# Shared expert split by its inner size around the routed blocks, and a float32 quarter in the experts' first layers

**Trace summary.** How to read it: one execution, slowest core, us unless ns; L and a number is a source line. 1 busy time by engine, 2 the same in 40 slices (tenths; PEclk the granted TensorE clock), 3 DMA queues, 4 the chain that set the end, 5 groups by cost and what they waited for, 6 DMA issues and landing times.

```text
span 891.6 us, 16642 instructions; the slowest of 8 cores (855.6 to 891.6 us)
## 1 busy us (share of the span) xinstructions
PE 719.4 (81%) x6036; PEld 429.0 (48%) x6036; DVE 392.6 (44%) x762; ACT 247.9 (28%) x507; POOL 217.9 (24%) x254
## 2 busy tenths in 40 slices
PE   0468899999899999995369669859979978679973
PEld 0233333335455444442258458647867867553331
DVE  3865734437555576321013313413424333324877
ACT  1567413344441412120113113202322322210000
POOL 0360000000020400000524324414534444214531
PEclk9969999999999999998579989978999999989997
DMA  8999999999999999998996999995595697966998
GB/s 262 235 151 103 108 120 107 108 111 118 141 139 160 134 119 130 111 110 102 271 234 210 290 198 260 276 252 119 169 276 141 212 247 230 264 146 225 325 331 298
DMA packets 46910, 168.09 MB, mean 189 GB/s; under 512 B 15033, under 2 KB 15161, under 8 KB 42096
## 3 DMA queue, kind: packets, MB, share of 16 engines
q0 software_dynamic: 31936, 119.63, 75.7%
q1 hardware_dynamic: 10224, 32.73, 10.2%
q10 hardware_dynamic: 4672, 14.68, 4.9%
HBM read 324.56 MB, written 70.78 MB: 443 GB/s over the span
## 4 chain that ended last, share of the span: by engine, by line
PE 46%; DMA 29%; DVE 8%; issue 6%; another core or an unknown queue 6%; ACT 3%; POOL 1%; DVEq 0%; SPq 0%; ACTq 0%; POOLq 0%
DMA fmA<-w,hbuf 9%; DMA warena<-w,hbuf 7%; PE psA L525 6%; DMA warena<-w_bf,hbuf 6%; PE psB L525 6%; DMA fmA<-y_dr,hbuf 5%; PE psG L525 4%; PE psE L544 2%; PE psF L673 2%; DMA xres<-x_in 2%; PE psD L538 2%; PE psF L537 2%; PE psC L537 2%; PE psH L538 2%
## 5 line engine op out<-in xcount | busy, mean ns | idle before, releaser
L525 PE MATMUL psB<-hbuf,warena 128*128 128x128 bf16 x992 | 62.9, 223 | 7.7 <-DMA warena<-w_bf,hbuf 6.3
L525 PEld LDWEIGHTS psB<-hbuf,warena 128*128 128x128 bf16 x992 | 59.4, 100 | 12.9 <-issue 11.1
L544 PE MATMUL psE<-idbf,stage 128*128 128x128 bf16 x304 | 27.0, 240 | 41.4 <-DVE stage L1103 31.0
L525 PE MATMUL psG<-hbuf,fmA 128*128 128x128 bf16 x512 | 36.9, 239 | 26.7 <-DMA fmA<-w_bf,hbuf 26.7
L396 POOL DMA_DIRECT2D warena<-sw x2 | 1.1, 548 | 226.0 <-PE psE L544 226.0
L525 PE MATMUL psA<-hbuf,warena 128*128 128x128 bf16 x512 | 37.6, 241 | 20.2 <-DMA warena<-w_bf,hbuf 20.2
L1028 ACT COPY hbuf<-psE 128x1024 bf16<-128x1024 bf16 x47 | 48.3, 1027 | 13.3 <-PE psE L544 13.3
L525 PEld LDWEIGHTS psG<-hbuf,fmA 128*128 128x128 bf16 x512 | 34.9, 108 | 31.5 <-issue 29.1
L421 POOL DMA_INDIRECT warena<-w_bf,hbuf x31 | 30.7, 989 | 75.1 <-DMA w_bf<-w 48.8
L415 POOL DMA_INDIRECT stage<-ln_dr,hbuf x24 | 24.1, 1006 | 101.4 <-DVE hbuf L1410 56.2
L525 PEld LDWEIGHTS psA<-hbuf,warena 128*128 128x128 bf16 x512 | 35.7, 110 | 26.1 <-issue 24.2
(11 more groups left out here) (383 smaller groups left out, 1730.9 us busy)
## 6 DMA issues: line engine op xcount, KB each, us to landing
w_bf<-w POOLq DMA_DIRECT2D x64, 512.0 KB, 94.9
y_dr<-hbuf SPq DMA_DIRECT2D x16, 512.0 KB
y_dr<-pPT SPq DMA_DIRECT2D x16, 512.0 KB
out<-xres ACTq DMA_DIRECT2D x16, 512.0 KB
y_dr<-scr SPq DMA_DIRECT2D x15, 512.0 KB
warena<-sw POOLq DMA_DIRECT2D x3, 2048.0 KB, 26.3
xres<-x_in ACTq DMA_DIRECT2D x4, 1024.0 KB, 15.5
xres<-x_in SPq DMA_DIRECT2D x4, 1024.0 KB, 24.7
```

Of the source, the lines that this page charges most:

```text
L525: m = e.matmul(ps, l, r, start=first and i == 0, stop=final and i == n - 1)
L544: m = e.transpose(o, i, iden[b:b + p, b:b + p])
```

**Timings so far.**

| what | value |
|---|---|
| time, median of 3 | 896.33 us (894.48 to 898.74) |
| profiled execution, its own time | 893.22 us |
| its span on the slowest core | 891.6 us |
| spans of all cores | 855.6 to 891.6 us |
| TensorE matmul busy | 719.4 us (81%) |
| VectorE / ScalarE / GpSimd busy | 392.6 / 247.9 / 217.9 us |
| GpSimd's DMA queue (q0) | 119.63 MB, 75.7% of the 16 DMA engines' span |

**Computes.**

```python
x = x + attention(layernorm(x))        # 8 x 2048 x 1024
xf = layernorm(x)
logits = xf @ gate_w.T                 # 16 experts
_, topk_idx = top_k(logits + expert_bias, 2)
gatew = ...                            # sigmoid scores of the two, normalized
for e in range(16):                    # inner size 512
    h = silu(xf @ w1[e].T + b1[e]) * (xf @ w3[e].T + b3[e])
    y = y + gatew[:, e:e+1] * (h @ w2[e].T + b2[e])
hs = silu(xf @ sw1.T + sb1) * (xf @ sw3.T + sb3)      # shared expert, inner size 1024
out = x + y + hs @ sw2.T + sb2
```

**Modification.** The hidden layer and the output of the shared expert are split by the inner size. Half 0 (hidden and output) runs ahead of the routed blocks, and its output is added to the residual there; half 1 (hidden, then output) runs after the last block. Of each expert's w1 and w3, 6144 of 8192 columns are cast ahead to bf16; the other 2048 stay float32 and are cast by the gather. The buffers of lane 1 move to another arena, so that its first gather need not wait for the end of the shared hidden layer. In the tail the gathered rows are added while half 1's hidden layer is computed.

```diff
+AHEAD, AHEAD_DMAS = 6144, 3
-    "w13": [NE * 128, 8192], "w2": [NE * 128, 4096],
+    "w13a": [NE * 128, AHEAD], "w13b": [NE * 128, 8192 - AHEAD], "w2": [NE * 128, 4096],
...
-    W13 = [warena[:, 8192:16384], fmA[:, 0:8192], warena[:, 0:8192]]
-    W2 = [warena[:, 16384:20480], fmA[:, 8192:12288], fmA[:, 12288:16384]]
+    W13 = [warena[:, 8192:16384], fmB[:, 8192:16384], warena[:, 0:8192]]
+    W2 = [warena[:, 16384:20480], fmB[:, 0:4096], fmB[:, 4096:8192]]
+    SW13 = [warena[:, 8192:16384], warena[:, 0:8192]]
+    SW2 = [warena[:, 0:4096], fmB[:, 4096:8192]]
+    SHID = [fmB[:, 0:8192], warena[:, 8192:16384]]
...
         def cast_ahead(x):
-            for q in range(4):
-                e.dma_start(out=w13_bf[x * 128:(x + 1) * 128, q * 2048:(q + 1) * 2048],
-                            in_=W["w13"][x * 128:(x + 1) * 128, q * 2048:(q + 1) * 2048]
+            for c0 in range(0, AHEAD, AHEAD // AHEAD_DMAS):
+                c1 = c0 + AHEAD // AHEAD_DMAS
+                e.dma_start(out=w13_bf[x * 128:(x + 1) * 128, c0:c1], in_=W["w13a"][x * 128:(x + 1) * 128, c0:c1]
                             ).then_inc(landed("ahead"), 16)
...
-            e.indirect_dma_start(out=W13[lane], out_offset=None, in_=w13_bf,
+            e.indirect_dma_start(out=W13[lane][:, 0:AHEAD], out_offset=None, in_=w13_bf,
+                                 in_offset=bass.IndirectOffsetOnAxis(ap=widx[:, b:b + 1], axis=0),
+                                 bounds_check=lim, oob_is_err=False).then_inc(landed(f"w13_{lane}"), 16)
+            e.indirect_dma_start(out=W13[lane][:, AHEAD:8192], out_offset=None, in_=W["w13b"],
...
         gather_hidden(0)
         gather_output(0)
+        gather_hidden(1)
...
-        e.wait_ge(*pe.of("sh3", 1, 1, 3))
-        gather_hidden(1)
-        e.wait_ge(*pe.of("sh3", 1, 2, 3))
+        e.wait_ge(*pe.of("so", 0, NTT - 1))
         gather_output(1)
-        e.wait_ge(*pe.of("sh3", 1, 3, 3))
         gather_hidden(2)
         gather_output(2)
...
             if s == NBLK - 3:
                 e.wait_ge(*pe.of("bh", s, 1))
-                e.dma_start(out=pieces(SW2), in_=pieces(W["sw2"])).then_inc(landed("sw2"), 16)
+                cast_shared_hidden(1)
+            if s == NBLK - 2:
+                e.wait_ge(*pe.of("by", s - 1))
+                cast_shared_output(1)
...
+        def shared_hidden(j):
+            half, tc, fc = j // 16, j // 4 % 4, j % 4
+            p1, p3 = hbanks(j)
+            for w, ps in enumerate((p1, p3)):
+                if w == 1 and j % 16 >= 2:
+                    e.wait_ge(*dve.of("shm", j - 2))
+                group(ps[:, :], [(SW13[half][:, w * 4096 + dc * 512 + fc * 128: w * 4096 + dc * 512 + (fc + 1) * 128],
+                                  lnT(dc, tc * 512, (tc + 1) * 512)) for dc in range(NDC)]
+                      ).then_inc(*pe.tick(f"sh{2 * w + 1}", half, tc, fc))
+
+        def shared_output(half, ts):
+            pc, pd = ybanks(ts)
+            gT = gateT[ts // 8][0:17, ts % 8 * 128:(ts % 8 + 1) * 128]
+            group2(pc[:, :], pd[:, :],
+                   [SHID[half][:, fc * 2048 + ts * 128: fc * 2048 + (ts + 1) * 128] for fc in range(4)],
+                   [SW2[half][:, fc * 1024: fc * 1024 + 512] for fc in range(4)],
+                   [SW2[half][:, fc * 1024 + 512:(fc + 1) * 1024] for fc in range(4)],
+                   pre_c=[(gT, b2all[0:17, 0:512])] if half == 1 else (),
+                   pre_d=[(gT, b2all[0:17, 512:1024])] if half == 1 else ()
+                   ).then_inc(*pe.tick("so", half, ts))
...
+        for ts in range(NTT):
+            if ts == 0:
+                e.wait_ge(*dve.of("shm", 15))
+            elif ts >= 2:
+                e.wait_ge(*dve.of("sye1", 0, ts - 2))
+            shared_output(0, ts)
+            if ts == 0:
+                e.wait_ge(*dve.of("hots"))
...
-        e.wait_ge(landed("sw2"), 16)
+        e.wait_ge(landed("sw13_1"), 16)
+        for j in range(16, 32):
...
+            shared_hidden(j)
+        e.wait_ge(landed("sw2_1"), 16)
...
         for ts in range(NTT):
...
+            shared_output(1, ts)
...
-        for ts in range(NTT + 1):
-            if ts < NTT:
-                shared_out(ts)
-            if ts >= 1:
-                experts_out(ts - 1)
+        for j in range(16, 32):
+            shared_product(j)
+            if j >= 20:
+                experts_out(j - 20)
+        for ts in range(NTT):
+            if ts < 4:
+                experts_out(12 + ts)
+            after_own()
+            shared_out(1, ts)
```

More of the change, by code:

```diff
@@ L118, in program @@
     W = {k: nc.dram_tensor(k, shp, F32, kind="ExternalInput").ap() for k, shp in WEIGHT_SHAPES.items()}
-    w13_bf = nc.dram_tensor("w13_bf", [NE * 128, 8192], BF16, kind="Internal").ap()
+    w13_bf = nc.dram_tensor("w13_bf", [NE * 128, AHEAD], BF16, kind="Internal").ap()
     ln2_dr = nc.dram_tensor("ln2_dr", [N, D], BF16, kind="Internal").ap()
@@ L213, in program @@
     bsil = [hbuf[:, 5120:5376].bitcast(F32), hbuf[:, 5376:5632].bitcast(F32), scr8[:, 0:128], scr8[:, 128:256]]
-    W13 = [warena[:, 8192:16384], fmA[:, 0:8192], warena[:, 0:8192]]
-    W2 = [warena[:, 16384:20480], fmA[:, 8192:12288], fmA[:, 12288:16384]]
[L216 to L219, removed]
+    W13 = [warena[:, 8192:16384], fmB[:, 8192:16384], warena[:, 0:8192]]
[3 more added lines that the diff above has]
+    SHID = [fmB[:, 0:8192], warena[:, 8192:16384]]
+    yall = [ap.bitcast(F32) for ap in (warena[:, 16384:20480], fmB[:, 8192:12288], fmB[:, 12288:16384],
+                                       fmB[:, 0:4096])]
+    ssil = [[hbuf[:, 4096:5120].bitcast(F32), pPT[:, 0:1024].bitcast(F32)],
+            [scr8[:, 1024:1536], scr8[:, 1536:2048]]]
     gateT = [xg[3], xg[0]]
@@ L251, in lnT, with hbanks @@
         return fmA[:, at: at + c1 - c0]
-    def hbanks(k):
-        return (psA, psB) if k == 0 else (psD, psH)
+    def hbanks(j):
+        return (psA, psB) if j % 2 == 0 else (psD, psH) if j < 16 else (psG, psF)
     def hidden_bank(s, w):
@@ L388, in cast_ahead, with cast_shared_hidden, cast_shared_output @@
         def cast_ahead(x):
-            for q in range(4):
-                e.dma_start(out=w13_bf[x * 128:(x + 1) * 128, q * 2048:(q + 1) * 2048],
-                            in_=W["w13"][x * 128:(x + 1) * 128, q * 2048:(q + 1) * 2048]
+            for c0 in range(0, AHEAD, AHEAD // AHEAD_DMAS):
+                c1 = c0 + AHEAD // AHEAD_DMAS
+                e.dma_start(out=w13_bf[x * 128:(x + 1) * 128, c0:c1], in_=W["w13a"][x * 128:(x + 1) * 128, c0:c1]
                             ).then_inc(landed("ahead"), 16)
[L394 to L397, removed]
+        def cast_shared_hidden(half):
+            e.dma_start(out=pieces(SW13[half]), in_=pieces(W["sw13"][half])).then_inc(landed(f"sw13_{half}"), 16)
+        def cast_shared_output(half):
+            e.dma_start(out=pieces(SW2[half]), in_=pieces(W["sw2"][:, half * 4096:(half + 1) * 4096])
+                        ).then_inc(landed(f"sw2_{half}"), 16)
         for x in range(0, 10):
@@ L401, in gpsimd_program @@
         e.wait_ge(*pe.of("pv", 11))
-        cast_shared(0)
+        cast_shared_hidden(0)
         for x in range(10, 12):
@@ L405, in gpsimd_program @@
         e.wait_ge(*pe.of("pv", NTT - 1))
-        cast_shared(1)
+        cast_shared_output(0)
         for x in range(12, NE):
@@ L439, in gpsimd_program @@
         e.wait_ge(*dve.of("widx"))
-        e.wait_ge(landed("ahead"), 64 * NE)
+        e.wait_ge(landed("ahead"), 16 * AHEAD_DMAS * NE)
         e.wait_ge(*pe.of("sh3", 0, 3, 3))
@@ L483, in gpsimd_program @@
             for c in range(2):
-                at = r * 2048 + c * 1024
-                e.indirect_dma_start(out=yall[:, at:at + 1024], out_offset=None, in_=y_dr,
+                e.indirect_dma_start(out=yall[r][:, c * 1024:(c + 1) * 1024], out_offset=None, in_=y_dr,
                                      in_offset=bass.IndirectOffsetOnAxis(ap=slots_i[:, c * 16 + ts: c * 16 + ts + 1],
@@ L733, in tensor_program @@
             attend(qi)
[L736 to L741, removed]
-                for fc in range(4):
[L743 to L786, removed]
@@ new lines, in tensor_program @@
+        e.wait_ge(landed("sw13_0"), 16)
+        for j in range(16):
+            if j == 12:
+                e.wait_ge(*act.of("lnev", 2, NTT - 1))
+            if j >= 2:
+                e.wait_ge(*act.of("ssi", j - 2))
+            elif j == 1:
+                e.wait_ge(*dve.of("x1b", NTT - 1))
+            else:
+                e.wait_ge(*act.of("exp", 3, NTT - 1))
+                e.wait_ge(*dve.of("gev", NTT - 5))
+            shared_hidden(j)
+            if j < 2:
+                turn_ln2(NTT - 2 + j)
+            if j < 3:
+                e.wait_ge(*dve.of("gev", NTT - 4 + j))
+                gate(NTT - 3 + j, psG)
+            if j == 5:
+                e.wait_ge(*dve.of("amask"))
+                e.wait_ge(landed("above"), 16)
```

(122 more changed lines are left out.)

**Estimate beforehand.** The prediction took the shared hidden layer and the last ahead-cast to hold up the routed blocks, and waits for expert weights to hold TensorE inside them. Its terms, -44 - 12 + 17 + 9 = -30 us, gave 866 us, range 843 to 889.

**After the run.** Slower: a run takes 0.8% more time than it did.

| what | before | after |
|---|---|---|
| time, median of 16 runs | 895.40 us | 903.45 us |
| ratio of after to before | | 1.008 (95% interval 1.0052 to 1.0108) |
| profiled execution: own time, span | 893.22, 891.6 us | 903.88, 902.2 us |
| spans of all cores | 855.6 to 891.6 us | 874.4 to 902.2 us |
| TensorE matmul / VectorE / GpSimd busy | 719.4 / 392.6 / 217.9 us | 722.5 / 412.3 / 260.6 us |

The account below looks back on a forecast made before the run.

Parts of the forecast that it names:

- The start of the blocks, -44 us: Ahead of the routed blocks: halved shared tiles and earlier casts let blocks start near 387 us, 44 us saved.
- The first waits, -12 us: Start of the routed blocks: TensorE's first waits for expert weights, which blocks 1 and 2 still had, shrink by about 12 us.
- Dearer loads, +17 us: Routed blocks: some 15 later expert loads, with 1 MB float32 for 0.5 MB bf16, cost 1 to 2 us more each: +17 us.
- The tail, +9 us: After the last block: hidden tiles 55.4 us, output tiles 34.6, drain about 6; 96 us against 87.3 before: +9 us.
- The strongest way to the other side: Expert loads and tail: float32 quarter costs 4 us a load, tail waits 15 us for its weight cast; about 910 us; slower: 0.07.

**Why the prediction was wrong.**

The prediction said 866 us (843 to 889), faster, as the sum of four terms: -44 us for the start of the blocks, -12 us for smaller first waits, +17 us for dearer expert loads, +9 us for the tail. The change was measured 0.8% slower than before (903.45 against 895.40 us, ratio 1.008, interval 1.0052 to 1.0108).

**The main cause.** The routed blocks do start 41 us earlier, but the loads of expert weights with their float32 quarter, and the longer tail, take more than that back: from the output of block 0 to that of block 46 it is 367.8 us instead of 333.9, and from there to the end 111.7 instead of 91.0 (means over the cores). That the first is the quarter's and the second the split's is shown by doing each alone. The quarter alone lengthens the blocks by 24.8 us and leaves the tail (90.1 us); the split alone lengthens the tail by 20.8 us and nearly leaves the blocks (+2.5 us). A third thing kept the start from paying for both: the cast queue ran empty for some 50 us.

**The start of the blocks, -44 us: near in size, wrong in one step.** Block 0's first matmul came at 389.6 us in the mean of the cores, against 430.7 before and 387 forecast. It was forecast that the last ahead-cast lands "some 80 us earlier, near 340", and ceases to matter. On core 4 the gather that waits for it started at 373.75 us, 48 us earlier than before and not 80, and block 0 still waited 5.4 us for its weights in the mean. The sum of the casts' time was right; that the queue would always have a cast to work on wasn't. The first 10 experts' casts are queued ahead of GpSimd's first wait for attention. When they were 40 they filled the time up to that wait; now they were 30, and the DMA share was 0.19 from 215 to 262 us. This could be read from the trace of before (core 1):

```profile
38.11 21.93 POOL L390 DMA_DIRECT2D w_bf<-w  x40
261.95 0.55 POOL L396 DMA_DIRECT2D warena<-sw  x1 [201.91 <-PE psE L544]
```

The DMA engines were full between these rows (digits of 9 in the page), so 40 casts lasted some 210 us, and 30 would end some 50 us before the wait does. With 13 experts' casts queued ahead of that wait instead of 10, and nothing else altered, the kernel took 882.66 us, 0.8% less than the kernel before beside it, where the change takes 0.8% more: some 14 us. All casts had then landed by 340 us, as forecast, and blocks 0 and 1 waited for no weights. The Trainium skill says in "DMA: Bandwidth & Descriptors", section "SWDGE vs HWDGE vs iDMA", that a cast during DMA can only be issued from GpSimd. The trace agrees in so far as all casts of this kernel are on GpSimd's queue, so what GpSimd waits for is in their way.

**The first waits, -12 us: wrong sign.** The prediction had the weights of blocks 0 and 1 gathered under the shared output tiles and let the waits of blocks 1 and 2 shrink. For blocks 1, 2 and 3 together TensorE waited 14.6 us before and 17.9 after, +3.3 us. The late casts made 9.6 of the 17.9 us: with 13 experts' casts queued first these waits were 8.3 us, none of them block 1's. What stays is mainly block 2's, 6.7 us. Its buffer holds the shared output weights until the last output tile, so its gather was issued only at 385.16 us there (core 4), and block 2 started at 403.76. The prediction left this step out.

**Dearer loads, +17 us: the mechanism right, the size too small.** The prediction took 15 later loads at 1 to 2 us each, an estimate for which it named no row. From block 2 to block 46 the change took 29.7 us more than before (344.1 against 314.4), the quarter alone 27.6, and two more profiles of the changed blocks some 23. Core 4 has 17 loads in all (2176 rows of 12,288 bytes, 128 a load), of which 14 are left for that stretch, so a load lengthened the blocks by 1.6 to 2.1 us. With as many gathers but a bf16 source the blocks took 343.2 us, 6.8 more than with one gather: the additional transfer is the smaller part, the float32 source the larger.

**The tail, +9 us: less than half of the 20.7 measured.** TensorE's hidden tiles took 55.9 us, as forecast (55.4). The output tiles took 46.8 us against 34.6 forecast. Two things are in it. Undisturbed, a tile of ten matmuls goes at 2.37 us and not at 2.16, 3 us over 16 tiles: around the two matmuls with 17 rows the starts lie 0.31 us apart instead of 0.22. And VectorE, which now has to multiply, add the gathered rows and empty PSUM in the same stretch, falls behind and holds TensorE up. On core 4 that was 3.47 us at the turn to the output tiles, and soon after it matmuls of 512 columns took 0.63 us instead of 0.38 for 10 us, with the granted clock at 0.74 and 0.75 from 850 to 860 and from 860 to 870 us (a mixture of its levels of 1.2 and 2.4 GHz). With the adds cut to 8 columns the output tiles took 38.6 us, and no core had such slow matmuls in them: 8.2 us are VectorE's, its waits and the lower clock behind them together. "TensorE: Matmul & The Clock Gate" of the Trainium skill, Part 1, says that the throttled state is the default and that activity releases it; the trace agrees in so far as the fall came behind waits. Another 3.0 us passed in the mean between block 46 and the first hidden tile, 10.2 us on core 6, which the sum put at nothing. In the trace TensorE waited there for the cast of the shared hidden weights, 9.96 us on core 6; no run took this wait away.

**The strongest way to the other side** was named as a float32 quarter at 4 us a load and a wait of 15 us for the tail's weight cast, 910 us. Both mechanisms were there, each at less than its size: 1.6 to 2.1 us a load, and a wait for the weight cast of 2.7 us in the mean. That the time came near 910 is in part luck, as VectorE's part of the tail and the idle queue, which weren't named, made up for it.

**What to carry to other kernels.**

When work is taken from a queue, look where the queue is refilled: transfers issued ahead of a wait have to fill the time up to that wait, and with a quarter of them gone the split point has to move. Here three experts' casts queued earlier turned a loss of 0.8% into a gain of 0.8%. Price a load by the time that the DMA engines need for it, not by the bytes that land, and where loads are already waited for, expect most of that price on the path. Work moved into a tail has to fit there on the engine that already drains the tail, not on TensorE alone.

**What the runs showed of the hardware.**

- A gather from float32 with a cast to bf16 on the way lands the same bytes as a bf16 gather and costs more of the engines' time: with a quarter of w1 and w3 so loaded, 56.37 MB took 259 us of the 16 engines' time, and 57.11 MB without it took 227 us (core 4, stretch of blocks).
- Splitting one bf16 gather in two added 6.8 us over 47 blocks on the same chip, 0.14 us each, and next to no time of the DMA engines (228 against 227 us on core 4).
- The granted clock fell behind short waits of a busy engine and stayed low while the engine was busy again. On core 4 a wait of 3.47 us was followed by some 2 us at full speed and then by 10 us in which matmuls of 512 columns took 0.63 us instead of 0.38 (windows at 0.74 and 0.75). On core 0 no wait was longer than 1.84 us; five of 1.1 to 1.8 us in 20 us were followed by the same pace from 866.7 to 877.1 us.
